# Order of score matmuls, weighted products and transposes in a grouped target-attention kernel

## The edit

In TensorE's order both score pieces of a group now stand ahead of both halves of the older group's products; before, the first half of the products stood between them. For the last whole group (u = 6) the old order is kept, but the first output projection moves from ahead of the second score piece to behind it. In VectorE's order, the transpose of load 1 of the next group moves from behind the transpose of the probabilities to between the maximum and that transpose. No instruction is added or taken away.

```diff
             for u in range(1, WHOLE):
                 transpose_rows(u, 0)
                 take_max(u - 1)
+                transpose_rows(u, 1)
                 transpose_probs(u - 1)
-                transpose_rows(u, 1)
                 transpose_rows(u, 2)
             transpose_rows(A1, 0)
             take_max(WHOLE - 1)
+            transpose_rows(A1, 1)
             transpose_probs(WHOLE - 1)
-            transpose_rows(A1, 1)
             transpose_rows(A1, 2)
...
-            for u in range(WHOLE):
+            for u in range(WHOLE - 1):
                 scores(u, 0)
+                scores(u, 1)
                 if u >= 1:
                     weighted(u - 1, 0)
-                if u >= 2:
-                    transpose_ctx(u - 2)
-                if u == WHOLE - 1:
-                    project(0, ps_y)
-                scores(u, 1)
-                if u >= 1:
+                    if u >= 2:
+                        transpose_ctx(u - 2)
                     weighted(u - 1, 1)
+            scores(WHOLE - 1, 0)
+            weighted(WHOLE - 2, 0)
+            transpose_ctx(WHOLE - 3)
+            scores(WHOLE - 1, 1)
+            project(0, ps_y)
+            weighted(WHOLE - 2, 1)
             scores(A1, 0)
             weighted(WHOLE - 1, 0)
             transpose_ctx(WHOLE - 2)
```

## The computation

```python
B = target_item.shape[0]
q = target_item @ W_q.T
k = history_sequence @ W_k.T
v = history_sequence @ W_v.T
q = q.reshape(B, NUM_HEADS, HEAD_DIM)
k = k.reshape(B, -1, NUM_HEADS, HEAD_DIM).transpose(0, 2, 1, 3)
v = v.reshape(B, -1, NUM_HEADS, HEAD_DIM).transpose(0, 2, 1, 3)
scores = jnp.einsum('bhd,bhld->bhl', q, k) / SCALE
m = (mask != 0)[:, None, :]
scores = jnp.where(m, scores, -jnp.inf)
attn = jax.nn.softmax(scores, axis=-1)
out = jnp.einsum('bhl,bhld->bhd', attn, v)
out = out.reshape(B, NUM_HEADS * HEAD_DIM)
return out @ W_o.T
```

## Baseline

| what | value |
|---|---|
| time, median of 3 runs | 122.47 us (121.22 to 123.31) |
| time of the profiled execution | 123.52 us |
| span of its slowest core (core 6) | 122.0 us |
| spans of the 8 cores | 117.2 to 122.0 us |
| TensorE busy, 1543 matmuls | 82.0 us, 67% of the span |
| VectorE busy | 75.5 us, 62% |
| ScalarE busy | 44.3 us, 36% |
| GpSimd busy | 28.9 us, 24% |
| history read from HBM | 26.81 MB |
| mean granted TensorE clock, core 6 | 0.899 |

### Its profile

The page is one execution under the profiler, slowest core; times in us unless marked ns, Lnnn a source line. Parts: engine busy times, 40 slices in busy tenths (PEclk is TensorE's granted clock), DMA queues, the critical chain, the costliest instruction groups (busy, mean ns, idle before and its releaser), DMA issues.

```text
span 122.0 us, 3800 instructions; the slowest of 8 cores (117.2 to 122.0 us)
## 1 busy us (share of the span) xinstructions
PE 82.0 (67%) x1543; PEld 56.5 (46%) x1543; DVE 75.5 (62%) x88; ACT 44.3 (36%) x157; POOL 28.9 (24%) x88
## 2 busy tenths in 40 slices
PE   0468588308991999193687956652969982799553
PEld 0223125204880576172655844432726862687532
DVE  4508967784949943993179769900696049744820
ACT  4220089962028002900037025300281048356720
POOL 5405995050006000600041014000140006041400
PEclk9999999975699599999869999997555999999998
DMA  1989999999999999999999997999500000000000
GB/s 44 262 252 331 333 299 336 320 346 323 348 355 321 342 340 343 345 337 324 356 332 247 339 305 274 264 324 309 197 0 5 0 5 3 22 5 5 0 16 5
DMA packets 4640, 27.17 MB, mean 223 GB/s; under 512 B 528, under 2 KB 912, under 8 KB 1936
## 3 DMA queue, kind: packets, MB, share of 16 engines
q1 hardware_dynamic: 4624, 26.95, 67.7%
HBM read 26.81 MB, written 0.13 MB: 221 GB/s over the span
## 4 chain that ended last, share of the span: by engine, by line
PE 40%; DVE 18%; issue 15%; ACT 12%; DMA 7%; POOL 4%; DVEq 1%; SPq 1%; ACTq 0%; POOLq 0%
PE ps_scores L535 20%; DVE xT L290 12%; PE ps_ctx L566 11%; DMA mask_in<-mask 7%; ACT keys L444 6%; PE ps_scores L543 4%; ACT probs L408 3%; DVE negmax L294 3%; ACT weights L201 2%; PE ps_y L596 2%; POOL masked L207 1%; POOL keys L265 1%; PE ps_trans L589 1%; PE ps_ctx L573 1%; DVE probsT L304 1%
## 5 line engine op out<-in xcount | busy, mean ns | idle before, releaser
L290 DVE STREAM_TRANSPOSE xT<-x 128x2048 f32<-128x2048 f32 (+4 forms) x28 | 56.5, 2054 | 7.7 <-DMA x<-hist 7.7
L535 PE MATMUL ps_scores<-xT,keys 128*32 128x128 f32 (+4 forms) x544 | 30.4, 369 | 20.3 <-DVE xT L290 17.3
L201 POOL COPY weights<-probsT 32x104 f32<-32x104 f32 (+2 forms) x60 | 15.5, 259 | 77.7 <-DVE probsT L304 75.6
L535 PEld LDWEIGHTS ps_scores<-xT,keys 128*32 128x32 f32 x544 | 17.7, 122 | 29.6 <-issue 27.6
L566 PE MATMUL ps_ctx<-x,weights 128*32 128x128 f32 x760 | 27.9, 299 | 2.3 <-DVE weights L201 1.2
L566 PEld LDWEIGHTS ps_ctx<-x,weights 128*32 128x32 f32 x760 | 24.0, 122 | 5.4 <-issue 4.8
L408 ACT ACTIVATE probs<-ps_scores,negmax 128x416 f32<-128x416 f32 (+3 forms) x10 | 5.4, 538 | 46.9 <-DVE negmax L294 46.9
L201 ACT COPY weights<-probsT 32x104 f32<-32x104 f32 (+2 forms) x78 | 20.8, 266 | 1.9 <-DVE probsT L304 0.9
L294 DVE TENSOR_REDUCE negmax<-ps_scores 128x1 f32<-128x417 f32 (+3 forms) x10 | 5.0, 502 | 23.0 <-PE ps_scores L543 21.6
L304 DVE STREAM_TRANSPOSE probsT<-probs 128x416 f32<-128x416 f32 (+3 forms) x10 | 5.2, 520 | 7.6 <-ACT probs L408 7.4
L444 ACT COPY keys<-x 32x128 f32<-32x128 f32 (+1 forms) x20 | 7.4, 370 | 4.1 <-POOL keys L265 3.8
(11 more groups left out here) (66 smaller groups left out, 48.1 us busy)
## 6 DMA issues: line engine op xcount, KB each, us to landing
x<-hist SPq DMA_DIRECT2D x14, 1024.0 KB, 15.9
x<-hist SPq DMA_DIRECT2D x7, 1152.0 KB, 18.8
x<-hist SPq DMA_DIRECT2D x5, 512.0 KB, 9.2
x<-consts SPq DMA_DIRECT2D x1, 384.0 KB, 3.6
x<-hist SPq DMA_DIRECT2D x1, 384.0 KB, 10.2
x<-hist SPq DMA_DIRECT2D x1, 256.0 KB, 9.8
mask_in<-mask SPq DMA_DIRECT2D x1, 200.0 KB, 8.4
y<-y_out SPq DMA_DIRECT2D x1, 64.0 KB, 1.5
```

The source lines that it names most:

```text
L201: last = engine_copy(dst[QUAD * a:QUAD * (a + 1), t0 - base:t1 - base, tile, a, :], probsT[u % 2][QUAD * tile:QUAD * (tile + 1), t0:t1, a, :])
L290: nc.vector.transpose(xT[g % 2][:, c0:c1], x[k][:, c0:c1]).then_inc(xT_ready, 1)
L535: last = nc.tensor.matmul(ps_scores[u % 2][QUAD * tile:QUAD * (tile + 1), first:first + (full - s0) * QUAD], keys[c][:, b, n0 + tile].rear ...
```

## On the chip

Run time went down by 8.1%.

| | before | after |
|---|---|---|
| time, median | 122.56 us (121.22 to 123.31, 4 runs) | 112.08 us (111.76 to 112.89, 4 runs) |
| ratio of the times | 1 | 0.9188, 95% interval 0.9091 to 0.9285 |
| profiled execution: time, span of its slowest core (core 6 in both) | 123.52, 122.0 us | 112.89, 111.3 us |
| TensorE busy | 82.0 us | 79.6 us |
| VectorE busy | 75.5 us | 76.0 us |

What follows compares the result with a forecast made beforehand. It took a two-engine ring to bound the whole groups, with history arrival limiting the gain. The seventh maximum at about 87 instead of 98.12 us, 1 us less behind it and 1 us taken back gave 111.5 us, range 105.5 to 118.

Steps and rivals of the forecast that it cites:

- the arrival of the history: In the whole groups: 3.3 MB a group at about 340 GB/s takes 9.6 us, which limits the gain.
- the ring: In the whole groups: a loop between VectorE and TensorE, not one engine, bounds the kernel at 12.5 us a group.
- 8.2 us for VectorE: VectorE's own work in a whole group: three transposes 6.94 us, a maximum 0.59 us, probabilities 0.61 us.
- the exponential's 1.09 us: VectorE idles 1.09 us a group until the exponential is done; the change covers this with a transpose.
- the wait for the products: VectorE idles ahead of the maximum, 4.57 us for the seventh, because the second score piece stands behind the older group's products.
- the ring's 12.5 us a group: Time of a whole group before the change, from the first maximum at 23.18 us to the seventh at 98.12 us.
- the seventh maximum comes at 87 us: End of the whole groups: about 82 us at the earliest, plus 5 us for pauses, instead of 98.12 us.
- the allowance of 5 us: Added ahead of the seventh maximum for TensorE's pauses under "issue", 3.6 and 3.0 us, meeting a ring with little slack.
- the part behind the seventh maximum: From the seventh maximum to the end: stays at 24 us, less 1 us for group 6's covered exponential.
- The 1 us that the prediction took back for the last loads: A deduction of 1 us from the forecast gain, made for the last loads.
- The rival: TensorE, pressed harder, pauses up to 12.5 us more under "issue", giving about 121 us; no separate chance was given.

## Review

### Why the prediction was right

**The main cause.** Predicted were 111.5 us; measured are 112.08 us. A group's scores are made in two pieces, the first from two of its three loads; pauses are TensorE's idle times under "issue", in which it waited for nothing that the profile shows. In the old order one ring ran through both engines: maximum, exponential, probabilities, transpose, first score piece, half of the older products, second score piece, maximum. Its quiet length, without pauses and at TensorE's full clock, was 9.91 us a group, as long as the 9.9 us in which a group's history arrived, so whatever TensorE lost was added. On the mean of eight cores that was 6.3 us of pauses and 5.5 us of first score pieces at the half clock, and the seven maxima were 12.02 us apart. The changed order takes the first score piece and the products out of the way of the next maximum. Its shortest step is VectorE's own work, 7.90 us, and the 2.0 us below the arrival of the history take up much of TensorE's losses: the maxima are 10.66 us apart, though the pauses were 7.7 us, no fewer than before, and the first score pieces still lost 3.4 us to the half clock. Extra matmuls of 1.09 us in each of five groups lengthened the old order's quiet step by 1.04 us and left the mean step of the new order at 10.71 us, though there the pauses were also shorter, 6.5 us.

**That the ring and not one engine sets the pace.** Right. With three groups' loads left out, the old order kept its 9.91 us a group, and the new one fell to 7.90 us. The prediction had 8.2 us for VectorE, adding rows that overlap a little.

**That the change opens the ring at two places, the exponential's 1.09 us and the wait for the products.** Right as to the places, but incomplete as to how they pay. The prediction took the whole distance between the ring's 12.5 us a group and VectorE's 8.2 us for waiting in the ring; some 2 us of each group were pauses and the half clock, which the ring passed on. It named no clock at all. And the two places don't add up: VectorE's new order alone gave 114.11 us, TensorE's alone 114.01 us, both 112.08 us (before: about 122.6 us). VectorE's part alone shortened the quiet step only from 9.91 to 9.76 us. It gained 6.5%, mostly by taking the first score piece, and with it the half clock, out of the ring; it still passed on the pauses, which happened to be 1.1 us shorter. With TensorE's part already in, VectorE's changed nothing in the steps (10.66 us apart, 10.55 us without it); what it added was 1.0 us behind the seventh maximum.

**That the arrival of the history, 9.6 us a group by the prediction, becomes the floor.** Right up to the fifth maximum, not behind it. The loads ran without a gap, 9.9 us a group. The first five maxima started 5.4 to 6.6 us after their group's last load had landed; before, that distance grew from 5.6 to 13.2 us. The sixth and the seventh came 8.3 and 9.8 us after it. In the six steps VectorE waited about 6 us for history and 9.7 us for scores, 7.3 us of the latter in the last two steps.

**That pauses stay and cost 5 us, so that the seventh maximum comes at 87 us.** The time came out, its parts only in part. The pauses stayed, 8.3 us on core 6, and the maximum came at 88.30 us there, and at 86.7 us in the mean. But the prediction had no term for the last whole group, which keeps the old order. With three groups' loads left out, its step took 10.4 us where the steps ahead of it took 7.9 us: 2.5 us that are not pauses and make up about half of the allowance of 5 us. That pauses and old order together came out near that allowance is luck. Against the kernel before, the seventh maximum came 9.8 us earlier on core 6 and 8.5 us in the mean; forecast were 11 us. The last step was the longest of core 6, 14.02 us, with a pause of 1.91 us in it. In its timeline the first half of the products also waits 1.30 us for ScalarE's weights, which stand in ScalarE's order behind the context of the older group, ready only after TensorE's second half. That reason for the wait is read from the timeline and the program; it wasn't tried.

The Trainium skill, Runtime: NRT & Kernel Launch, section "Instruction fetch mechanics", says that an engine's instructions are refilled in blocks of 16 KiB, 256 instructions, while it works, and that the cost is mostly hidden. The trace agrees on the size: 12 packets with 0.20 MB on the instruction queue, and pauses at places 123 to 126 matmuls apart, or a multiple of that, each matmul with its weight load. It ties the pauses to these packets: all 61 pauses on the eight cores before and after ended 0.9 to 1.7 us after one of them had landed (on core 6 before, packets landed at 57.3, 72.7 and 83.5 us and the pauses ended at 58.9, 73.7 and 84.6 us). It doesn't agree on the hiding: with the load traffic a pause was up to 3.8 us; with three groups' loads left out the pauses of the old order were 0.9 us a core in sum.

**That the part behind the seventh maximum shrinks by 1 us.** The part shrank by that: 23.8 to 23.0 us on core 6, 24.1 to 23.1 us in the mean. With TensorE's order alone it stayed at 24.2 us and with VectorE's alone it was 23.2 us, which fits the exponential of the last whole group, now covered. The 1 us that the prediction took back for the last loads isn't seen.

**The rival, that TensorE pauses more by the 12.5 us that it waited for transposes.** It didn't come true: 7.7 us of pauses instead of 6.3 in the mean. Its mechanism exists, though: with the extra matmuls in the old order TensorE paused 4.3 us less.

### What to carry to other kernels

List the work that lies between one maximum (or whatever closes the loop) and the next, over all engines, and compare its quiet length with the slowest stream that can't be sped up. If the loop is as long as that stream, each delay of any engine in it is paid in full; moving work whose time varies out of the loop can pay far more than the loop's quiet length shows, as here 6.5% from a loop that was only 0.15 us shorter. Two reorderings that free the same slack must not be added: try each alone.

### What the runs showed of the hardware

TensorE's pauses under "issue" came at fixed places of its program, some 250 instructions apart, and each ended 0.9 to 1.7 us after a 16 KB packet of the instruction queue had landed. What held the packet up isn't shown. The pauses followed the load traffic (6.3 us a core with it, 0.9 us with three groups' loads left out) and shrank to 2.0 us when extra matmuls gave the same stretch more time. On core 6 after, two pauses in a row:

```profile
46.93 1.06 PE L566 MATMUL ps_ctx<-x,weights 128*32 128x128 f32 x10 [2.46 <-issue]
...
54.54 0.85 PE L566 MATMUL ps_ctx<-x,weights 128*32 128x128 f32 x19 [0.65 <-issue]
```

The granted clock was half (0.50) at the start of the first score piece of group 1 on every core before, behind waits of 5.1 to 5.8 us, and in groups 2 to 6 the piece took over 2.8 us in 21 of 40 cases. With six filler matmuls put ahead of that piece, in the old order, it took 1.93 us, the time at the full clock, in 39 of these 40 cases, and no wait left behind the fillers was over 1.5 us; in group 1, where 3.7 to 4.4 us of waiting were left, it was slow on all eight cores. After nearly equal waits (2.52 and 2.65 us on core 6) it was once the half clock and once the full. Nor does it take a wait directly ahead: in the kernel after, the first score piece of group 3 followed other work without idle time, 1.2 to 2.1 us behind the end of a pause, and took 2.42 to 3.64 us on five of the eight cores and 1.93 us on the others. So a pause can cost clock as well. The Trainium skill, TensorE: Matmul & The Clock Gate, Part 1, says that the throttled state of 1.2 GHz is the default and that activity releases it to 2.4 GHz. The run with fillers agrees with that in groups 2 to 6.
